# Context and mask loads issued by GpSimd, query tails read from DRAM, and another order of the sync queue

### Which function is being tuned?

```python
KVH, GROUPS, HD = 8, 4, 8                         # 32 query heads of 8 channels, 1444 context rows
q = hidden_state @ Wq + bq                        # 100 x 256
k = encoder_hidden_state @ Wk + bk                # 1444 x 64
v = encoder_hidden_state @ Wv + bv                # 1444 x 64
scores = jnp.einsum('bkgld,bksd->bkgls', q, k) * scale
scores = scores + encoder_attention_mask[:, :, None, :, :]   # mask 100 x 1444, float32
attn = jax.nn.softmax(scores, axis=-1)
out = jnp.einsum('bkgls,bksd->bkgld', attn, v)
out = out.transpose(0, 3, 1, 2, 4).reshape(b, l, H) @ Wo + bo
x = out + hidden_state
# then a layer norm with gamma and beta
```

### What was edited?

GpSimd, which issued no transfer before, issues the loads of the context and of the mask, each in its own program order. It splits the next batch's mask near the start of a batch instead of at its end. The last 32 columns of the queries (`qtail`) are read from the queries in DRAM together with the stack, instead of from `qst` once that has landed; TensorE waits for all eight transfers of a stack at once. SyncE's order becomes stack, maxima, mask parts, residual rows, keys, stack, output, maxima.

```diff
-        LOADED, STACK = 16 * 4, 16 * 6
+        STACK = 16 * 8
+        def load_ctx(eng, b): ...                 # was sp only; the same transfer
+        def load_mask(eng, b, par): ...           # the same seven transfers
 # sync: load_stack
+                for p in range(2):
+                    to = slice(p * HALF_P, p * HALF_P + BLK)
+                    rows = q_blocks[b].rearrange("k (h e r) l -> h r k e l", h=4, e=HEAD)[2 * j + p]
+                    for a in range(2):
+                        sp.dma_start(qtail[i][to, 2 * p + a, :], rows[a * GQ + GQ - 1, :, :, L - TAIL:L])\
+                          .then_inc(S[f"kst_in{i}"], 16)
-            def load_tails(b, par, j):
-                need(S[f"kst_in{i}"], (b - par) * (STACK // 2) + LOADED)
-                    sp.dma_start(qtail[i][to, 2 * p:2 * p + 2, :], qst[i][to, :, QC - TAIL:QC])
 # sync: before the loop
-            load_mask(0, 0)
-            sp.wait_ge(S["kv_done"], 3)
-            load_ctx(1)
             sp.wait_ge(S["dve_set"], KST01_SET)
             sp.wait_ge(S["kparts_ready"], 1)
+            sp.wait_ge(S["pool_set"], MASK_SET)
             store_keys(0)
             load_stack(0, 0, 0)
             load_stack(0, 0, 1)
-            sp.wait_ge(S["pool_set"], MASK_SET)
-            load_tails(0, 0, 0)
-            load_tails(0, 0, 1)
-            load_mask(1, 1)
 # sync: one batch
             def body(b, par):
-                    need(S["kv_done"], 3 * b + 6)
-                    load_ctx(b + 2)
                     need(S["b_done"], 2 * UNITS * b)
                     load_stack(b + 1, 1 - par, 1)
-                    need(S["max_done"], 2 * STEPA * (b + 1))
-                    need(S["mparts_ready"], b + 1)
-                    load_mask(b + 2, par)
                 load_negmax(2 * b + 1, par, 1)
-                    load_tails(b + 1, 1 - par, 1)
+                    need(S["mparts_ready"], b + 2)
+                    load_mask3(b + 1, 1 - par)
                 need(S["x3_ready"], b)
                 sp.dma_start(x2b[:, :], x2_dram[b]).then_inc(S["x2_in"], 16)
                     store_keys(b + 2)
                     need(S["b_done"], 2 * UNITS * b + UNITS)
                     load_stack(b + 2, par, 0)
-                    load_negmax(2 * b + 2, 1 - par, 0)
-                    need(S["mparts_ready"], b + 2)
-                    need(S["b_done"], 2 * UNITS * b)
-                    load_mask3(b + 1, 1 - par)
-                    load_tails(b + 2, par, 0)
                     need(S["y_ready"], b)
                     sp.dma_start(out[b - 1], y_out[:, :]).then_inc(S["out_done"], 16)
+                    load_negmax(2 * b + 2, 1 - par, 0)
 # gpsimd: before the loop
+            load_mask(pool, 0, 0)
...
+            pool.wait_ge(S["kv_done"], 3)
+            load_ctx(pool, 1)
+            load_mask(pool, 1, 1)
             mask_parts(0, 0)
 # gpsimd: one batch
             def body(b, par):
                 max_parts(2 * b + 1)
+                    pool.wait_ge(S["kv_done"], 3 * b + 6)
+                    load_ctx(pool, b + 2)
+                    pool.wait_ge(S["max_done"], 2 * STEPA * (b + 1))
+                    pool.wait_ge(S["mparts_ready"], b + 1)
+                    load_mask(pool, b + 2, par)
+                    pool.wait_ge(S["mp_out"], 16 * b + 48)
+                    mask_parts(b + 1, 1 - par)
                     keys_stored(b + 1)
                     k_parts(b + 2, par)
...
                     max_parts(2 * b + 2)
-                    pool.wait_ge(S["mp_out"], 16 * b + 48)
-                    mask_parts(b + 1, 1 - par)
 # tensor
-                    pe.wait_ge(S[f"kst_in{ahead}"], (b + par) * (STACK // 2) + LOADED)
+                    pe.wait_ge(S[f"kst_in{ahead}"], (b + par) * (STACK // 2) + STACK)
```

More of the change, by code:

```diff
@@ L956, in parts, with load_ctx, load_mask @@
             alu.tensor_tensor(dst[:, 2, :], rest, dst[:, 1, :], ALU.subtract).then_inc(S[name + "_ready"], 1)
+        def load_ctx(eng, b):
+            eng.dma_start(ctx_t[:, :, :], d["ctx_t"][b].rearrange("(c p) s -> p c s", p=P)).then_inc(S["ctx_in"], 16)
+        def load_mask(eng, b, par):
+            for t in range(TILES):
+                first = t * P % L
+                eng.dma_start(mask[par][0:L - first, t, :], d["mask"][b, 0, first:L]).then_inc(S[f"mask_in{par}"], 16)
+                eng.dma_start(mask[par][L - first:P, t, :], d["mask"][b, 0, 0:P - L + first]).then_inc(S[f"mask_in{par}"], 16)
+            eng.dma_start(mask[par][:, TILES, :], d["mask"][b, 0, L - TAIL:L].unsqueeze(0).broadcast_to([HK, TAIL, S2]))\
+              .then_inc(S[f"mask_in{par}"], 16)
         @block.sync
@@ L981, in load_stack @@
                     sp.dma_start(kst[i][to, :, 0:S2], src).then_inc(S[f"kst_in{i}"], 16)
-            def load_tails(b, par, j):
-                i = slot(par, j, 0)
-                need(S[f"kst_in{i}"], (b - par) * (STACK // 2) + LOADED)
[L987 to L990, removed]
             def load_negmax(m, par, j):
@@ L1043, in _ @@
             load_stack(1, 1, 0)
-            load_tails(1, 1, 0)
             load_negmax(0, 0, 0)
             def body(b, par):
-                if not is_at(b, B - 1, B - 2):
-                    need(S["kv_done"], 3 * b + 6)
-                    load_ctx(b + 2)
                 if not is_at(b, B - 1):
@@ L1068, in body @@
                     load_stack(b + 2, par, 0)
-                if not is_at(b, B - 1):
-                    load_negmax(2 * b + 2, 1 - par, 0)
-                    need(S["mparts_ready"], b + 2)
-                    need(S["b_done"], 2 * UNITS * b)
-                    load_mask3(b + 1, 1 - par)
-                if not is_at(b, B - 1, B - 2):
-                    load_tails(b + 2, par, 0)
                 if not is_at(b, 0):
@@ L1078, in body @@
                     sp.dma_start(out[b - 1], y_out[:, :]).then_inc(S["out_done"], 16)
+                if not is_at(b, B - 1):
+                    load_negmax(2 * b + 2, 1 - par, 0)
             over_batches(sp, body)
@@ L1131, in body @@
                 max_parts(2 * b + 1)
+                if not is_at(b, B - 1, B - 2):
+                    pool.wait_ge(S["kv_done"], 3 * b + 6)
+                    pool.sem_inc(S["turn"], 1)
+                    load_ctx(pool, b + 2)
+                    pool.wait_ge(S["max_done"], 2 * STEPA * (b + 1))
+                    pool.wait_ge(S["mparts_ready"], b + 1)
+                    pool.sem_inc(S["turn"], 1)
+                    load_mask(pool, b + 2, par)
+                if not is_at(b, B - 1):
+                    pool.wait_ge(S["mp_out"], 16 * b + 48)
+                    mask_parts(b + 1, 1 - par)
                 if not is_at(b, B - 1, B - 2):
@@ L1289, in _ @@
                     keys_values(1, chunk, c, ps_b[:, chunk, :])
-            pe.wait_ge(S["kst_in0"], LOADED)
+            pe.wait_ge(S["kst_in0"], STACK)
             for step in range(STEPA):
@@ L1297, in _ @@
             pe.wait_ge(kv_act, 6)
-            pe.wait_ge(S["kst_in1"], LOADED)
+            pe.wait_ge(S["kst_in1"], STACK)
             for step in range(STEPA):
```

### Where does the old version spend its time?

One profiled execution on the slowest core, in us unless ns is written; L12 is line 12 of the kernel. 1 busy time (PEld: TensorE's weight loads), 2 busy tenths in 40 slices (PEclk: granted clock), 3 DMA queues, 4 the chain that ended last, 5 costly groups with the idle time before them and its releaser, 6 DMA issues.

```text
span 3556.0 us, 65046 instructions
## 1 busy us (share of the span) xinstructions
PE 2511.3 (71%) x15488; PEld 824.1 (23%) x15488; DVE 2175.4 (61%) x5977; ACT 1617.3 (45%) x3787; POOL 1052.5 (30%) x906
## 2 busy tenths in 40 slices
PE   5767666557776767676767676777677767676777
PEld 2333333311121212122212121222122212121221
DVE  4888888566555555555555555656565656565660
ACT  1223222104555545455545554555555545454555
POOL 3222232042333333333333333333333323232320
PEclk8877878758888888888888888989898988888886
DMA  4245544354444443433333333333333434343310
GB/s 124 63 81 90 78 72 68 38 138 120 115 112 113 113 109 102 112 102 108 101 106 101 108 103 109 101 106 103 104 105 104 114 101 112 100 109 104 103 44 14
DMA packets 183212, 347.61 MB, mean 98 GB/s; under 512 B 85208, under 2 KB 111818, under 8 KB 180502
## 3 DMA queue, kind: packets, MB, share of 16 engines
q1 hardware_dynamic: 179984, 335.54, 38.3%
q10 hardware_dynamic: 2694, 5.78, 0.5%
HBM read 256.91 MB, written 83.55 MB: 96 GB/s over the span
## 4 chain that ended last, share of the span: by engine, by line
PE 29%; DMA 23%; issue 8%; POOL 7%; SPq 5%; ACT 5%; DVE 2%; ACTq 0%; POOLq 0%; DVEq 0%
PE ps_o L1275 9%; DMA qtail<-qst 9%; PE ps_b L1261 7%; PE ps_m L1181 6%; DMA mp_dram<-mp 6%; DMA ctx_t<-in_ctx_t 5%; ACT probs L1439 4%; PE ps_a L1212 4%; POOL zeros L1111 3%; SPq L1012 2%; SPq L989 2%; DMA mask<-mp_dram 1%; DMA nm_dram<-nm 1%; POOL y L1157 1%; PE ps_m L1240 1%
## 5 line engine op out<-in xcount | busy, mean ns | idle before, releaser
L1477 DVE CUSTOM_DVE_ANT_0 masked<-ps_a,mask 128x482 bf16<-128x482 f32 (+1 forms) x2496 | 1536.9, 655 | 1122.8 <-PE ps_a L1212 1071.7
L1439 ACT ACTIVATE probs<-ps_b 128x400 f32<-128x400 f32 (+1 forms) x3072 | 1308.9, 509 | 920.0 <-PE ps_b L1261 913.6
L1261 PE MATMUL ps_b<-qst,kst 51*128 51x400 bf16 x3072 | 824.5, 355 | 647.9 <-DMA qtail<-qst 342.4
L1212 PE MATMUL ps_a<-kst,qst 48*128 48x482 bf16 (+1 forms) x2304 | 767.2, 398 | 90.7 <-issue 71.6
L1275 PE MATMUL ps_o<-probs,v 128*9 128x400 f32 x6144 | 708.7, 536 | 0.0
L1261 PEld LDWEIGHTS ps_b<-qst,kst 51*128 51x128 bf16 x3072 | 217.9, 95 | 1316.2 <-ACT probs L1439 800.2
L949 POOL CAST max<-rowmax 128x13 bf16<-128x13 f32 x64 | 12.7, 199 | 912.0 <-DVE rowmax L1485 912.0
L1212 PEld LDWEIGHTS ps_a<-kst,qst 48*128 48x128 bf16 x2304 | 183.5, 95 | 344.5 <-DVE mx L1477 194.0
L1181 PE MATMUL ps_m<-ctx_t,wkv 128*128 128x482 f32 x360 | 232.3, 733 | 5.5 <-DMA ctx_t<-in_ctx_t 5.4
L949 POOL CAST kp<-kvt 64x1444 bf16<-64x1444 f32 x31 | 42.8, 1381 | 624.6 <-ACT kvt L1388 589.8
L1477 DVE DVE_READ_ACCUMULATOR2_ANT mx<- 128x1 f32 x2496 | 205.7, 82 | 0.0
(11 more groups left out here) (160 smaller groups left out, 2325.1 us busy)
## 6 DMA issues: line engine op xcount, KB each, us to landing
ctx_t<-in_ctx_t SPq DMA_DIRECT2D x31, 1444.0 KB, 19.6
k_blocks<-kp SPq DMA_DIRECT2D x192, 180.5 KB
kst<-k_blocks SPq DMA_DIRECT2D x128, 270.8 KB
mask<-mp_dram SPq DMA_DIRECT2D x96, 287.7 KB
mp_dram<-mp SPq DMA_DIRECT2D x32, 846.1 KB
vb<-v_dram SPq DMA_DIRECT2D x128, 200.0 KB, 4.5
mask<-in_mask SPq DMA_DIRECT2D x32, 722.0 KB
mask<-in_mask SPq DMA_DIRECT2D x32, 564.1 KB
```

Source lines behind the costliest of these rows:

```text
L1212: mm = nc.tensor.matmul(dst, qst[i][rows, u % 2, t * P:(t + 1) * P], kst[i][rows, u % 2, s0:s0 + n], start=True, stop=True)
L1261: mm = nc.tensor.matmul(dst[:, 0:QC], kst[i][side, u % 2, keys], qst[i][side, u % 2, :], start=True, stop=not masked, skip_group_check=True)
L1439: nc.scalar.activation(probs[s % 2][0:rows, u, :], ps_b[0:rows, (HK * s + k) % RING, 0:QC], ACT.Exp)\
L1477: nc.vector.tensor_tensor_reduce(masked[:, step % RING, 0:n], ps_a[:, step % RING, 0:n], mask[mpar][:, t, s0:s0 + n], 1.0, -3e38, ALU.add, ...
```

### How fast was the old version?

| | before |
|---|---|
| median of 3 runs, us | 3577.82 (3568.61 to 3580.31) |
| profiled execution, us | 3557.74 |
| its span, us | 3556.0 |
| granted TensorE clock, mean | 0.838 |
| TensorE busy | 2511.3 us, 71% |
| VectorE busy | 2175.4 us, 61% |
| ScalarE busy | 1617.3 us, 45% |
| GpSimd busy | 1052.5 us, 30% |
| HBM traffic over the span | 96 GB/s |

### Did it help?

Faster: a run takes 4.0% less time than it did.

The changed kernel takes 3430.60 us (median of 4 runs, 3419.49 to 3444.45) where the kernel before takes 3573.22 us: a ratio of 0.9604, with a 95% interval of 0.9560 to 0.9648. The profiled execution took 3444.45 us.

The account below looks back on a forecast made before the run. TensorE's waiting at batch boundaries, not an engine at its peak, was taken as the bound: 3.5 + 3.0 + 1 + 7 = 14.5 us instead of 19.8, over 30 boundaries 159 us less, giving 3420 us, range 3320 to 3540.

Parts of the forecast that it names:

- this step: At the boundary between batches: splitting the mask a batch earlier removes TensorE's first wait, within a 13.08 us gap.
- The context load: Ahead of the key and value projection: it waits for GpSimd's split of the row maxima, then lands in about 7 us.
- The reason that the prediction gave for the gate: At a batch's start: the split of the maxima, 3.0 us after TensorE starts, needs the batch's first scores.
- The way to a slower kernel: At each boundary: contention returns the context load to 19.6 us, the boundary grows to 27.1 us, about 3797 us; slower 0.13.
- The sum: From the end of a batch to the projection: 14.5 us instead of 19.8, some 5.3 us over 30 boundaries, 159 us.
- the 3.5 us for TensorE's branch and first instructions: First term of the boundary after the change: TensorE's branch and first instructions take 3.5 us, an estimate.
- 3.0 us for the maxima: Second term of the boundary: GpSimd's split of the row maxima ends 3.0 us after TensorE starts the batch.
- 1 for the issue on GpSimd: Third term of the boundary: issuing the context load on GpSimd takes 1 us, estimated from SyncE's 0.44.
- 7 for the transfer: Last term of the boundary: the context transfer takes 7 us; it had landed in as little as 6.7, median 19.6.
- The old side: Boundary in the kernel before: 19.8 us from the last matmul's end to the projection, taken for every batch.
- The batch of about 83.7 us: Length given for every batch of the kernel before, 19.8 us of it from end to projection.
- nothing for the start: Start of the kernel: the forecast counted no gain or loss there, only the 30 boundaries.

### Why was the prediction right in time and sign, and which of its steps were off?

**Main cause.** Before, TensorE stood 12.5 to 12.9 us at the start of a batch, waiting for the three bfloat16 parts of the mask that GpSimd split late in the batch before. (These are medians of two kinds of boundary between batches: the program's loop holds two batches, so it jumps back at every second boundary.) In the change the parts' loads leave 35.5 us before the batch ends, not 7. With that alone undone in the changed kernel it took 3572.92 us, against 3573.22 before: no gain is left. With that alone done in the kernel before it took 3386.54 us. The prediction named this step, and it holds. It said that the split moves a batch earlier; it moves within its batch, from 27 us before the batch's end to 66.

**The context load.** The prediction said that it is now gated by the first row maxima of the batch and that it lands in about 7 us without the mask's parts ahead of it. Both hold: it leaves 0.6 us after GpSimd's split of the maxima, 3.6 us after TensorE starts, and lands in 7.3 us (median; 19.6 before). With the load issued ahead of the split of the maxima the kernel took 3306.87 us, so the gate costs 124 us of what the change could have brought. The reason that the prediction gave for the gate is off: those maxima do not need the new batch's first scores. All that goes into them was done when the batch before ended; VectorE's program puts their last reduction behind the first masked maximum of the new batch. The way to a slower kernel, the load at its old 19.6 us, did not come true; its longest was 14.8 us.

**The sum.** It gave 14.5 us from the end of a batch to the projection of keys and values instead of 19.8. Measured medians are 15.1 where the loop does not jump back (19.9 before) and 19.3 where it does (25.8 before). The mis-sized term is the 3.5 us for TensorE's branch and first instructions, for which the prediction had no row: the gap is 4.2 us at the one kind and 8.4 at the other, 6.3 on average. The other three terms were close: 3.0 us for the maxima (3.05 at the boundary read), 1 for the issue on GpSimd (0.85), 7 for the transfer (7.3). The old side was too small as well, since it was read at the shorter kind. (The batch of about 83.7 us that the prediction names is 86.1 in the trace; the sum does not use it.) That the two errors cancel is luck: 5.3 us were forecast, and the means over all 30 boundaries fell from 22.3 to 17.0, also 5.3. Where the loop jumps, part of the fall is not the prediction's: a second stop, in which TensorE waits for nothing that the profile shows, went from 6.2 us to 2.3. The gap itself is in all likelihood the fetch of instructions: at all 30 boundaries TensorE restarts 1.6 to 2.4 us after a 16 KB transfer of instructions has ended, whether the gap is 4 us or 9. No run took the branch away.

**What is lost again.** From the projection to the end of the batch the changed kernel needs 64.9 us instead of 64.0 (means of 27 batches), which is why the period fell by 4.4 us and not by 5.3. The granted clock in that stretch fell from 0.97 to 0.94 on average; between 6 and 10 us behind the projection it is 0.72, where it was 0.95. Two such stretches of the changed kernel (length, busy times by engine, granted clock as PEclk, DMA share, GB/s):

```profile
core 0: us, PE busy (x) PEld busy (x) DVE busy (x) ACT busy (x) POOL busy (x), PEclk, DMA share, GB/s
1564.90:1628.20 63.30, 55.26 (x398) 16.54 (x398) 45.59 (x150) 41.04 (x99) 23.18 (x19) 0.97 0.38 100
...
1726.00:1791.50 65.50, 58.02 (x398) 16.95 (x398) 45.60 (x150) 41.17 (x99) 24.39 (x19) 0.92 0.35 100
```

With the same 398 matmuls the stretch takes 2.2 us longer at 0.92 than at 0.97. With the stop for the context removed (its load issued ahead of the split of the maxima) the stretch is 63.5 us at 0.96. The prediction left the clock after the boundary out. It also counted nothing for the start: the first projection comes 5.9 us later, and what follows the last one is 9.6 us longer.

**The parts not priced.** The prediction gave nothing for the tails, the last 32 columns of the queries; read from DRAM alone, with the mask split late, they bring 96 us (3477.31 us). Little of that is left once the split is early: with the early split, and context and mask loads by SyncE, the ratio to the kernel before is 0.9433 with tails from DRAM and 0.9493 with tails copied, and the intervals overlap. That fits a gain in the very wait that the early split removes. Nor did the prediction weigh what GpSimd's loads cost against leaving them on SyncE: with context and mask loads given back to SyncE, everything else as in the change but the output's store, the kernel took 3360.75 us, 60 to 70 us less. At the boundaries the two are even on average: SyncE's loads save 3.8 us where the loop does not jump and cost 3.9 us where it does. The difference is in the rest of the batch, where the clock is higher, in the start and in the end. So the forecast of 3420 met 3430.60 with the right mechanism, but partly because errors that it did not see offset each other. One part of this stays open: why the tails from DRAM help when the split is late. Copying them at another place in the queue did not (3577.09 us); that they hold back the mask loads is only likely.

### What carries over to other kernels?

When a profile names a transfer as what ended a wait, look at what else landed in the same microsecond and at which semaphores the instruction counts: here the profile named a copy of query columns, and the mask's parts, just ahead of it in the queue, were what TensorE waited for. Then ask whether the data are read at all: here no matmul read the mask's parts, as the mask was all zeros, and the wait stood in the branch that does not need them too. Before a load is moved to another engine's program order, ask which of that engine's waits it will then stand behind; here the context load, which needed only a buffer that the batch before had done with, was put behind a result of the batch in which it is read. A load that everything in a batch waits for belongs ahead of that engine's first wait.

### What did the runs show of the hardware?

After a stop of 4.3 us TensorE's granted clock stood at the lower of its two levels. Three stretches of the changed kernel, the end of a batch, the gap, and the first work after it, with the columns as above:

```profile
1541.00:1549.10 8.10, 6.69 (x65) 2.32 (x61) 6.39 (x23) 5.95 (x16) 0.00 (x0) 1.00 0.01 3
1549.20:1553.40 4.20, 0.00 (x0) 0.00 (x0) 0.40 (x2) 0.00 (x0) 0.00 (x0) 0.78 0.18 42
1553.40:1560.30 6.90, 6.62 (x30) 1.40 (x30) 3.93 (x13) 3.83 (x9) 4.03 (x10) 0.50 0.60 142
```

It was 1.00 (2.4 GHz) before the gap and 0.50 (1.2 GHz) in the 6.9 us after it; eight matmuls of L1266 that took 0.85 us then took 1.52. The stop of 4.3 us, instead of 13, did not spare the slow start.

The three loads of the mask's parts, 863 KB together, took 15.2 to 20.7 us (medians by kernel) where the context's 1444 KB took 5.9 us at best. Their 96 loads made 384 updates of their semaphore in the trace, four each. The Trainium skill, page "DMA: Bandwidth & Descriptors", section "Why a DMA increments its semaphore by 16 and not by 1", says that a transfer issued by SyncE uses the largest number of engines up to 16 that divides the outer dimension of both sides, and that each engine adds one update beside one by the issuer. For 102 partitions read as 3 x 34 rows that would be 3 engines, an estimate by that page; the four updates agree, and no run here changed the shape.
